# Twin row halves for the max scores and maxima over 1024 keys in a 16-head attention on one core

### Which function is being tuned?

```python
HD = D // H                       # 128 // 16 = 8
SCALING = (D / H) ** 0.5
scores = jnp.einsum('bhqd,bhkd->bhqk', q, k) / SCALING
att = jax.nn.softmax(scores, axis=-1)
out = jnp.einsum('bhal,bhlv->bhav', att, v)
...
# the later attention is the same under a causal mask
```

### What was edited?

Each head's operand stack is laid out anew: the six larger of the nine products (48 rows) stand twice, at partitions 0 to 47 and 64 to 111, and the rest, with a factor of two in the keys, fills the rows between and after; the maximum has rows 120 to 122. An exp unit contracts all 123 rows, which gives twice the score, and the exponential's scale is halved. A max tile covers up to 1024 keys in a buffer of two banks and is made by two matmuls of 48 rows, one for each row half and each half of the keys; it leaves out the three smallest products. VectorE reduces such a tile in one instruction. There are two max buffers in place of three, and three score buffers in place of four. Four operand stacks rotate in place of sixteen that stay; the store of the projection adds two doubled key parts. The copy of a finished head moves from VectorE to ScalarE. All heads are unrolled.

```diff
@@ -26,9 +26,12 @@
 H = 16
 HD = D // H
 PARTS = 3
-ROWS = PARTS * PARTS * HD
-MROW = 96
+K_PARTS = 5
+MAIN = 48
+TWIN = 64
+MROW = 120
 KROWS = MROW + PARTS
+STACKS = 4
 VW = 32
 SCALE = 1.0 / float(np.sqrt(HD))
 
...
-        for half in range(T // MAX_KEYS):
-            n = min(MAX_KEYS, keys - half * MAX_KEYS)
-            if n > 0:
-                tiles.append((i, half, half * MAX_KEYS, n))
+        count = -(-keys // MAX_KEYS)
+        n = keys // count
+        tiles += [(i, part, part * n, n) for part in range(count)]
     return tiles
...
+TURN = -1
+MAX_KEYS = 1024
+MAX_SLOTS = 2
+EXP_SLOTS = 3
+PROB_SLOTS = 3
+PV_LAG = 4
+AHEAD = 0.2
+TURN_LAG = 4
...
-        ps_max = [ctx.enter_context(nc.psum_tensor(f"{name}_ps_max{s}", [P, MAX_KEYS], F32))
+        ps_max = [ctx.enter_context(nc.psum_tensor(f"{name}_ps_max{s}", [P, 2, CH], F32))
                   for s in range(MAX_SLOTS)]
         ps_exp = [ctx.enter_context(nc.psum_tensor(f"{name}_ps_exp{s}", [P, CH], F32)) for s in range(EXP_SLOTS)]
         ps_out = ctx.enter_context(nc.psum_tensor(f"{name}_ps_out", [P, CH], F32))
...
+        n_load = 16 * 16
+
+        def load_queries(eng, h):
+            s, rows, dram = h % STACKS, slice(h * HD, (h + 1) * HD), mem.q_parts_dram
+            for base in (0, TWIN):
+                at = base
+                for part, times in ((0, 3), (1, 2), (2, 1)):
+                    eng.dma_start(QS[at:at + times * HD, s, :], dram[part:part + 1, rows, :].broadcast_to(
+                        [times, HD, T])).then_inc(loads[s], 16)
+                    at += times * HD
+            eng.dma_start(QS[MAIN:MAIN + 2 * HD, s, :], dram[1:3, rows, :]).then_inc(loads[s], 16)
+            eng.dma_start(QS[TWIN + MAIN:TWIN + MAIN + HD, s, :], dram[2:3, rows, :]).then_inc(loads[s], 16)
+
+        def load_keys(eng, h):
+            s, rows, dram = h % STACKS, slice(h * HD, (h + 1) * HD), mem.k_parts_dram
+            for base in (0, TWIN):
+                at = base
+                for parts in (3, 2, 1):
+                    eng.dma_start(KS[at:at + parts * HD, s, :], dram[0:parts, rows, :]).then_inc(loads[s], 16)
+                    at += parts * HD
+            eng.dma_start(KS[MAIN:MAIN + 2 * HD, s, :], dram[3:5, rows, :]).then_inc(loads[s], 16)
+            eng.dma_start(KS[TWIN + MAIN:TWIN + MAIN + HD, s, :], dram[3:4, rows, :]).then_inc(loads[s], 16)
+
+        def load_max(eng, h):
+            for g in range(PARTS):
+                eng.dma_start(QS[MROW + g:MROW + g + 1, h % STACKS, :].rearrange("o (i p) -> o i p", p=P),
+                              m_parts[:, g, :]).then_inc(m_loaded, 16)
+
         block = ctx.enter_context(nc.Block())
...
+            load_queries(sp, 0)
+            for h in range(1, H):
+                if h >= STACKS:
+                    sp.wait_ge(exp_scores, (h - STACKS + 1) * NU)
+                load_queries(sp, h)
+                load_keys(sp, h)
...
             def max_tile(h, k):
-                i, half, key0, n = mtiles[k]
+                i, part, key0, n = mtiles[k]
+                s = h % STACKS
                 if k == 0:
-                    if not first_head(h):
+                    pe.wait_ge(loads[s], n_load * (h // STACKS + 1))
+                if k >= MAX_SLOTS:
+                    pe.wait_ge(max_taken, h * NM + k - MAX_SLOTS + 1)
+                elif h:
+                    pe.wait_ge(max_taken, h * NM + k - MAX_SLOTS + 1)
+                    if mslot_of[k] == turn_slot:
                         pe.wait_ge(m_ready, h)
-                    pe.wait_ge(heads_loaded, h + 1)
-                    if isinstance(h, int) and h < 2:
-                        pe.wait_ge(filled_rest if h else filled_first, 48)
-                elif mbefore[k] >= 0:
-                    pe.wait_ge(max_taken, h * NM + (mbefore[k] + 1))
                 out = ps_max[mslot_of[k]]
-                last = causal and key0 + n == (i + 1) * P
-                for a in range(0, n, CH):
-                    m = min(CH, n - a)
-                    masked = last and a + m == n
-                    mm = nc.tensor.matmul(out[:, a:a + m],
-                                          QS[0:MROW, bass.ds(h * T + i * P, P)],
-                                          KS[0:MROW, bass.ds(h * T + (key0 + a), m)],
-                                          start=True, stop=not masked)
-                    if masked:
-                        mm = nc.tensor.matmul(out[:, n - P:n], mem.ident_bf[:, :], mem.hide_later_keys[:, :],
-                                              start=False, stop=True)
+                masked = causal and key0 + n == (i + 1) * P
+                pieces = 2 if n >= 2 * P else 1
+                m = n // pieces
+                for a in range(pieces):
+                    r = slice(a * TWIN, a * TWIN + MAIN)
+                    last = a == pieces - 1
+                    mm = nc.tensor.matmul(out[:, a, 0:m], QS[r, s, i * P:(i + 1) * P],
+                                          KS[r, s, key0 + a * m:key0 + (a + 1) * m],
+                                          start=True, stop=not (masked and last))
+                if masked:
+                    mm = nc.tensor.matmul(out[:, pieces - 1, m - P:m], mem.ident_bf[:, :], mem.hide_later_keys[:, :],
+                                          start=False, stop=True)
                 mm.then_inc(max_scores, 1)
 
             def transpose_max(h):
                 pe.wait_ge(max_folded, h + 1)
-                nc.tensor.transpose(ps_max[0][0:NT, 0:P], neg_max[:, :], mem.ident[:, :]).then_inc(max_scores, 1)
+                nc.tensor.transpose(ps_max[turn_slot][0:NT, 0, 0:P], neg_max[:, :],
+                                    mem.ident[:, :]).then_inc(max_turned, 1)
 
...
             for k in range(NM):
                 max_tile(0, k)
+            max_tile(1, 0)
             transpose_max(0)
-            for k in range(ahead):
+            for k in range(1, ahead):
                 max_tile(1, k)
-            head(0, 2)
-            with pe.Fori(1, H - 2) as h:
-                head(h, 2)
-            head(H - 2, 1)
-            head(H - 1, 0)
+            pe.wait_ge(twos_set, 16)
+            for h in range(H):
+                head(h)
             for b in sorted(b for late in pv_plan for b in late if b < 0):
                 pv(H - 1, NT + b)
 
         @block.scalar
         def _(act):
...
+            load_keys(act, 0)
+            act.dma_start(KS[MROW:KROWS, :, :], mem.twos[0:PARTS, :].unsqueeze(1).broadcast_to(
+                [PARTS, STACKS, T])).then_inc(twos_set, 16)
+
+            def save(h):
+                act.wait_ge(pv_done, (h + 1) * NT)
+                nc.scalar.activation(mem.heads_out[:, h * CH:(h + 1) * CH], ps_out[:, :],
+                                     ACT.Copy).then_inc(out_taken, 1)
+
+            for h in range(H):
                 for u, (kb, c, first) in enumerate(units):
                     b = blocks.index(kb)
-                    if u == group_of[b][0] and (pbefore[b] >= 0 or not first_head(h)):
+                    if h and u == save_at:
+                        save(h - 1)
+                    if u == group_of[b][0] and (pbefore[b] >= 0 or h):
                         act.wait_ge(pv_done, h * NT + (pbefore[b] + 1))
                     act.wait_ge(exp_scores, h * NU + (u + 1))
                     nc.scalar.activation(probs[:, pslot_of[b], c, first * P:CH],
                                          ps_exp[slot_of[u]][:, 0:(TPC - first) * P],
-                                         ACT.Exp, scale=SCALE).then_inc(probs_ready, 1)
-            head(0)
-            with act.Fori(1, H) as h:
-                head(h)
+                                         ACT.Exp, scale=SCALE / 2).then_inc(probs_ready, 1)
+            save(H - 1)
 
         @block.vector
         def _(dve):
...
             def maxima(h, tiles):
                 for k in tiles:
-                    i, half, _, n = mtiles[k]
-                    dve.wait_ge(max_scores, h * (NM + 1) + (k + 1))
-                    nc.vector.tensor_reduce(part_max[:, i, half:half + 1], ps_max[mslot_of[k]][:, 0:n], AX.X,
+                    i, part, _, n = mtiles[k]
+                    pieces = 2 if n >= 2 * P else 1
+                    dve.wait_ge(max_scores, h * NM + (k + 1))
+                    nc.vector.tensor_reduce(part_max[:, i, part:part + 1],
+                                            ps_max[mslot_of[k]][:, 0:pieces, 0:n // pieces], AX.XY,
                                             ALU.max).then_inc(max_taken, 1)
 
             def fold(h):
 
                 dve.wait_ge(max_taken, (h + 1) * NM)
+                if h:
+                    dve.wait_ge(max_turned, h)
                 nc.vector.tensor_reduce(neg_max[:, :], part_max[:, :, :], AX.X, ALU.max,
                                         negate=True).then_inc(max_folded, 1)
-                dve.wait_ge(max_scores, (h + 1) * (NM + 1))
-                turned = ps_max[0][0:NT, 0:P]
```

(129 more changed lines are left out.)

### Where does the old version spend its time?

One profiled execution on the slowest core, in us unless ns is written; L12 is line 12 of the kernel. 1 busy time (PEld: TensorE's weight loads), 2 busy tenths in 40 slices (PEclk: granted clock), 3 DMA queues, 4 the chain that ended last, 5 costly groups with the idle time before them and its releaser, 6 DMA issues. The chain is left out here.

```text
span 2088.9 us, 42262 instructions
## 1 busy us (share of the span) xinstructions
PE 1853.9 (89%) x12264; PEld 807.0 (39%) x12264; DVE 1468.4 (70%) x2946; ACT 1224.6 (59%) x2949; POOL 316.6 (15%) x366
## 2 busy tenths in 40 slices
PE   3799999999999999689977899665799999999888
PEld 1122222222222222346654566442234444344446
DVE  5888888888888885267755677646677877777232
ACT  2067676676766768457752777422466666666440
POOL 2000000000000000155532555400000000000010
PEclk9599999999999999879998999886899999999965
DMA  3311000000000000301100001005110000000100
GB/s 112 103 79 61 0 0 0 0 0 0 0 0 0 0 0 1 135 19 24 28 20 3 22 23 28 14 13 153 76 79 8 0 0 0 0 0 1 35 0 21
DMA packets 31605, 55.56 MB, mean 27 GB/s; under 512 B 13286, under 2 KB 16856, under 8 KB 31032
## 3 DMA queue, kind: packets, MB, share of 16 engines
q1 hardware_dynamic: 26732, 47.69, 6.9%
q10 hardware_dynamic: 1740, 6.69, 1.4%
q0 software_dynamic: 3072, 0.40, 0.1%
HBM read 35.75 MB, written 9.44 MB: 22 GB/s over the span
## 5 line engine op out<-in xcount | busy, mean ns | idle before, releaser
L376 ACT ACTIVATE mix_probs<-mix_ps_exp 128x512 f32<-128x512 f32 (+3 forms) x1952 | 859.5, 516 | 471.1 <-PE mix_ps_exp L304 368.0
L389 DVE TENSOR_REDUCE mix_part_max<-mix_ps_max 128x1 f32<-128x512 f32 (+3 forms) x1664 | 989.2, 652 | 203.1 <-PE mix_ps_max L284 116.2
L284 PE MATMUL mix_ps_max<-mix_KS,mix_QS 96*128 (+2 forms) x1664 | 628.6, 386 | 74.8 <-SPq L236 31.9
L304 PE MATMUL mix_ps_exp<-mix_QS,mix_KS 99*128 (+4 forms) x1952 | 603.4, 341 | 1.2 <-ACT mix_probs L376 0.8
L322 PE MATMUL mix_ps_out<-mix_probs,mix_v_head 128*32 128x512 f32 (+3 forms) x3904 | 463.0, 521 | 0.6 <-ACT mix_probs L376 0.5
L304 PEld LDWEIGHTS mix_ps_exp<-mix_QS,mix_KS 99*128 (+1 forms) x1952 | 178.1, 98 | 458.1 <-issue 255.4
L284 PEld LDWEIGHTS mix_ps_max<-mix_KS,mix_QS 96*128 (+1 forms) x1664 | 163.2, 98 | 296.8 <-DVE mix_part_max L389 126.6
L258 POOL DMA_DIRECT2D mix_QS<-mix_m_parts x96 | 47.0, 490 | 962.8 <-DVE mix_m_parts L407 959.6
L1059 ACT ACTIVATE local_probs<-local_ps_s,local_neg_max,local_inv_norm_q 128x128 f32<-128x128 f32 x256 | 113.3, 462 | 71.3 <-DVE local_neg_max L1126 71.3
L322 PEld LDWEIGHTS mix_ps_out<-mix_probs,mix_v_head 128*32 128x32 f32 x3904 | 79.9, 108 | 157.7 <-ACT mix_probs L376 123.8
L1093 DVE TENSOR_TENSOR local_straight_k<-local_ps_k,local_cos 128x512 f32<-128x512 f32 x32 | 22.1, 691 | 94.3 <-ACT local_squares_k L1019 94.3
(11 more groups left out here) (189 smaller groups left out, 1793.5 us busy)
## 6 DMA issues: line engine op xcount, KB each, us to landing
mix_QS<-q_parts SPq DMA_DIRECT2D x96, 96.0 KB
mix_KS<-k_parts SPq DMA_DIRECT2D x96, 96.0 KB
local_v_shift<-local_v SPq DMA_DIRECT2D x62, 128.0 KB, 2.2
q_parts<-proj_parts SPq DMA_DIRECT2D x6, 512.0 KB, 2.6
k_parts<-proj_parts SPq DMA_DIRECT2D x6, 512.0 KB, 2.6
mix_QS<-in_fill ACTq DMA_DIRECT2D x2, 1440.0 KB
mix_KS<-in_fill ACTq DMA_DIRECT2D x2, 1440.0 KB
mix_QS<-mix_m_parts POOLq DMA_DIRECT2D x96, 4.0 KB, 1.6
```

Source lines behind the costliest of these rows:

```text
L284: mm = nc.tensor.matmul(out[:, a:a + m], QS[0:MROW, bass.ds(h * T + i * P, P)], KS[0:MROW, bass.ds(h * T + (key0 + a), m)], start=True, st ...
L304: mm = nc.tensor.matmul(out[:, 0:n].rearrange("k (j p) -> k j p", p=P), KS[0:KROWS, bass.ds(h * T + kb * P, P)], queries[:, c, first:TPC, ...
L376: nc.scalar.activation(probs[:, pslot_of[b], c, first * P:CH], ps_exp[slot_of[u]][:, 0:(TPC - first) * P], ACT.Exp, scale=SCALE).then_inc( ...
L389: nc.vector.tensor_reduce(part_max[:, i, half:half + 1], ps_max[mslot_of[k]][:, 0:n], AX.X, ALU.max).then_inc(max_taken, 1)
```

### How fast was the old version?

| | |
|---|---|
| time, median (lowest to highest) of 3 | 2089.94 us (2088.44 to 2091.43) |
| span of the profiled execution | 2088.9 us |
| TensorE matmul busy | 1853.9 us, 89% |
| VectorE busy | 1468.4 us, 70% |
| ScalarE busy | 1224.6 us, 59% |
| first attention, by its pv matmuls | about 70 to 870 us |
| causal attention | about 1440 to 1960 us |

### What was predicted before the run?

TensorE was taken as the bound, VectorE near it; 80 us off the first attention and 55 us off the causal one, less about 10 us for doubled key parts, partly given back, gave 1957 us, range 1905 to 2025.

### What happened to the run time?

Run time went up by 1.1%.

The changed kernel takes 2113.74 us in the median (2109.69 to 2117.68), against 2090.68 us; the ratio is 1.0112, interval 1.0097 to 1.0127. It is slower by 1.1%. The profiled span grew from 2088.9 to 2111.8 us, although TensorE's, VectorE's and the max matmuls' busy times all fell.

What follows compares the result with a forecast made beforehand.

Steps and rivals of the forecast that it cites:

- TensorE bounds the attentions: Both attentions: TensorE the bound, busy 98% of the time, VectorE 87% and 79%, ScalarE about 70%.
- the overlap of the two row halves: Max matmuls: tiles of two row halves overlap, as 1024 matmuls of 281 ns took 71.9 us.
- a pair frees two slots of 0.22 us in a block: First attention: if pairs overlap fully, a block loses two 0.22 us slots; TensorE needs 2.31 us, 37 us a head.
- the price of one score buffer fewer: First attention: one score and one max buffer fewer, with three engines close, counted within the 42.5 us a head.
- a head at 42.5 us: First attention: 42.5 us a head expected in place of 47.4, 5 us times 16, 80 us off.
- two maxima over 1024 keys: VectorE in a block: two reductions over 1024 keys about 2.3 us; with fold and split some 39.5 us a head.
- The doubled key parts: Doubled key parts and their stores cost about 10 us; shorter loads at the start give some back.
- The clock: Strongest rival: TensorE with more gaps loses its clock; at 1.2 GHz over 60 us a head, near 2400 us; slower 0.04.

### Why was the prediction wrong?

The forecast was 1957 us, a gain of 6%; the kernel takes 2113.7 us and is 1.1% slower. The main cause is a price that the forecast put at nothing: TensorE starts about 0.10 us later at each change between 123-row and 48-row matmuls. With both matmuls of a max tile on the same row half, so that the changes remain and nothing overlaps, the kernel takes 2250.7 us (one execution); with full rows, without the changes, 2137.1 us. So the changes cost 114 us of the 137 us that the overlap is worth (2250.7 less 2113.7 us), and the row halves bring only 23 us net. The second cause is the score buffer that the larger max tiles displaced: the kernel before with three score buffers in place of four, and nothing else changed, takes 2135.9 us, 45 us more. The remaining parts cost nothing in sum: with tiles of 512 keys, full rows and four score buffers the otherwise changed kernel takes 2089.6 us, as before. 45 less 23 is the loss of 23 us, within 2 us.

- That TensorE bounds the attentions was right, and so was the overlap of the two row halves: the second matmul of a pair starts 3 ns after the first.
- The step that failed first was that a pair frees two slots of 0.22 us in a block (four exp units, their max tiles and a pv block), so that TensorE needs 2.31 us. A start beside a pair comes 0.32 us after the one before it in place of 0.22 us. Per block that is three more steps of 0.32 us (one into each of two pairs, one from a pair to an exp unit; the step from a max matmul to the pv block was 0.31 us before the change too). So 0.44 us saved less 0.30 us spent leaves 0.14 us of a block of 2.97 us, or 2.2 us a head; measured against full rows it is 2.0 us. Run by run: with both matmuls on the same half, so that only the changes remain, middle heads took 51.5 us in the first attention and 35.7 us in the causal one; with full rows 48.3 and 31.9 us; with the overlapping halves 46.3 and 32.4 us. The changes cost 3.2 us a head in the first attention and 3.8 us in the causal one, the overlap gives back 5.2 and 3.3 us. In the causal attention the tiles are shorter, and the saving shrinks with their columns (without overlap the second matmul of a tile starts 0.17 us after the first there, 0.23 us in the first attention, medians), while the price does not; so the halves lose there. The Trainium skill, "TensorEngine Tiling (Array Packing)", section "Key Properties", states that a change of tiling mode drains TensorE. The trace agrees in so far as each change delayed the next start by 0.09 to 0.10 us; what TensorE does meanwhile it does not show.
- The second step that failed was the price of one score buffer fewer. In the first attention the forecast put a head at 42.5 us where VectorE, the slowest engine by its estimate, needed 39.5 us; those 3 us a head were room enough for the 17 us that the buffer costs there in all (743.3 to 760.3 us with that change alone). For the causal attention it had no term, and there the buffer costs 26.5 us (479.5 to 506.0 us). TensorE works in order: the fourth unit of a block waits for ScalarE to read the first buffer, and everything behind it waits too. In the last head of the first attention, which has no max tiles, a block went from 1.96 to 2.39 us and the head from 31.6 to 38.1 us with the buffer taken away alone (2.45 and 39.8 us in the changed kernel).
- VectorE came out as estimated, 2.36 us for two maxima over 1024 keys, but shorter VectorE work brought nothing: the kernel with full rows, with VectorE busy for 160.9 of 200 us of the first attention, took no less than the kernel before with three score buffers, with 171.5 of 200 us (2137.1 and 2135.9 us).
- The doubled key parts were put at 10 us, less what shorter loads give back. With full rows what lies outside the attentions took 866.7 us, before the change 866.1 us, so the two cancel there within 1 us; with the row halves it took 861.3 us.
- The clock, named as the strongest way to a slower time, stayed at its full level of 2.4 GHz in the middle of both attentions (granted clock 1.00). The kernel became slower without it.

Not tried: row halves beside four score buffers. Two max buffers of two banks, four score buffers and the output need nine banks, one more than the eight that the kernel's buffers fill (a bank here is 512 f32 values on each partition). The prices of the changes and of the overlap were measured beside three score buffers; what the halves would give beside four is open.

### What carries over to other kernels?

Before packing matmuls on row halves, count how often the order of work goes from one tile size to another, and set the price of a change, read from a trace that mixes the sizes, against the columns saved; here the shorter tiles of the causal attention lost. When a larger tile displaces a buffer between two engines that alternate in a fixed order, price that buffer by itself, by taking one away from the kernel before: here it cost 45 us, twice what the row halves brought.

### What did the runs show of the hardware?

A change between bf16 matmuls over 123 rows and matmuls over 48 rows moved the next start from 0.22 to about 0.32 us (512 columns, granted clock 1.00), in both directions, whether or not the 48-row matmuls overlapped. Two 48-row matmuls on different row halves, at partitions 0 to 47 and 64 to 111, started 3 ns apart; on the same half they started 0.226 us apart. The steps from 96-row max matmuls to the 32-column pv matmuls had shown 0.31 us before the change. That may be the same price, standing in the trace all along, but the pv matmuls also differ in data type (f32), and no run separates the two.
